# Recurrence: the scan's input product made by GpSimd, the chunks' table passes ahead of a group's first scan

**Profiler page.** How to read it: one execution, slowest core, us unless ns; L and a number is a source line. 1 busy time by engine, 2 the same in 40 slices (tenths; PEclk the granted TensorE clock), 3 DMA queues, 4 the chain that set the end, 5 groups by cost and what they waited for, 6 DMA issues and landing times. The chain is left out here.

```text
span 3301.3 us, 46679 instructions
## 1 busy us (share of the span) xinstructions
PE 3150.3 (95%) x15444; PEld 1824.7 (55%) x15445; DVE 1954.0 (59%) x4751; ACT 1568.3 (48%) x3527; POOL 709.9 (22%) x847
## 2 busy tenths in 40 slices
PE   8899998998999989999998999999999999999999
PEld 4455555555666663333335666665555666666555
DVE  6999996551111146666655887885323777776332
ACT  5666662221222226666664666664222566555221
POOL 1000002650000035555533232231011111112111
PEclk9999999998999999999999999999999999999999
DMA  9800004113111121111101000000001000000000
GB/s 334 289 1 0 1 1 148 38 48 99 44 44 45 46 77 28 29 29 29 26 13 39 10 10 8 11 7 30 0 0 35 9 10 10 8 9 5 13 13 26
DMA packets 114253, 134.09 MB, mean 41 GB/s; under 512 B 14478, under 2 KB 100342, under 8 KB 113786
## 3 DMA queue, kind: packets, MB, share of 16 engines
q1 hardware_dynamic: 106042, 109.54, 10.2%
q0 software_dynamic: 7872, 21.77, 2.1%
q10 hardware_dynamic: 128, 0.10, 0.0%
HBM read 60.30 MB, written 60.83 MB: 37 GB/s over the span
## 5 line engine op out<-in xcount | busy, mean ns | idle before, releaser
L1801 DVE CUSTOM_DVE_ANT_0 sb_win_masked<-ps_win_pss,sb_win_around 128x384 f32<-128x384 f32 (+1 forms) x512 | 256.3, 538 | 178.3 <-PE ps_win_pss L1929 178.2
L2438 PE MATMUL ps_loc_psa<-sb_stk_w,sb_loc_hT 128*128 128x512 f32 x768 | 349.6, 605 | 2.7 <-ACT sb_loc_hT L2194 2.7
L2227 ACT ACTIVATE sb_loc_pr<-ps_loc_psw,sb_loc_nb,sb_loc_sc 128x256 f32<-128x256 f32 x512 | 281.2, 568 | 119.1 <-DVE sb_loc_nb L2359 119.1
L1929 PE MATMUL ps_win_pss<-sb_win_kT,sb_win_q 32*128 32x384 f32 (+1 forms) x1024 | 231.6, 523 | 36.1 <-DVE sb_win_qtok L1801 34.1
L1663 ACT ACTIVATE sb_win_pT<-ps_win_pst 128x512 f32<-128x512 f32 x368 | 199.8, 595 | 126.1 <-PE ps_win_pst L1940 122.7
L2438 PEld LDWEIGHTS ps_loc_psa<-sb_stk_w,sb_loc_hT 128*128 128x128 f32 x768 | 141.7, 191 | 178.7 <-issue 178.7
L749 PE MATMUL ps_rec_psp<-sb_rec_hT,sb_rec_w 128*128 128x512 f32 x512 | 232.3, 597 | 0.8 <-DVE sb_keep_modf L504 0.8
L2675 ACT ACTIVATE sb_mlp_gl<-ps_mlp_ps,sb_stk_col 128x512 f32<-128x512 f32 x96 | 65.9, 687 | 332.1 <-PE ps_mlp_ps L2767 332.0
L2721 DVE SCALAR_TENSOR_TENSOR sb_mlp_hid<-ps_mlp_ps,sb_stk_col,sb_mlp_gl 128x512 f32<-128x512 f32 (+1 forms) x112 | 75.1, 672 | 244.6 <-ACT sb_mlp_gl L2675 244.4
L1940 PE MATMUL ps_win_pst<-sb_win_qm,sb_win_kT 32*128 32x512 f32 x736 | 212.9, 652 | 1.5 <-ACT sb_win_pT L1663 0.8
L2140 POOL TENSOR_TENSOR sb_loc_t<-sb_loc_t 128x512 f32<-128x512 f32 x64 | 81.3, 1270 | 618.4 <-DVE sb_loc_t L2308 618.4
(11 more groups left out here) (355 smaller groups left out, 6637.6 us busy)
## 6 DMA issues: line engine op xcount, KB each, us to landing
sorted_tokens<-sb_rec_blank SPq DMA_DIRECT2D x9, 4224.0 KB, 30.2
sb_exp_rows<-sorted_tokens SPq DMA_DIRECT2D x71, 128.0 KB, 2.0
expert_results<-sb_exp_res SPq DMA_DIRECT2D x71, 128.0 KB, 1.7
sb_moe_w_in<-in_L_ffn_w_in_eDF SPq DMA_DIRECT2D x8, 512.0 KB, 10.7
sb_moe_w_sw<-in_L_ffn_w_swiglu_eDF SPq DMA_DIRECT2D x8, 512.0 KB, 10.7
sb_exp_w_out<-in_L_ffn_w_out_eFD POOLq DMA_DIRECT2D x8, 512.0 KB, 9.3
sb_stk_angles<-in_angles SPq DMA_DIRECT2D x32, 128.0 KB, 3.8
sb_stk_xs_b<-sb_stk_y SPq DMA_DIRECT2D x64, 63.5 KB
```

The costliest lines, as they stand in the source:

```text
L1801: nc.vector.tensor_tensor_reduce(masked[:, pair % 2, j, 0:keys], pss[:, (n + j) % PLAIN, 0:keys], around[:, first:first + keys], 1.0, -3e3 ...
L1929: nc.tensor.matmul(pss[:, n % PLAIN, 0:len(keys) * P], q[rows, u % RINGS, g], kT[rows, keys[0]:keys[-1] + 1].rearrange("p a n -> p (a n)") ...
L2227: e = nc.scalar.activation(pr[:, hf, h], psw[:, hf, h // 2, h % 2 * 256:h % 2 * 256 + 256], ACT.Exp, scale=sc8[:, b, hh:hh + 1], bias=nb[: ...
L2438: t = nc.tensor.matmul(psa[:, c], hT[:, b, k, 1 - k:P + 1 - k], w[:, k, c * 512:(c + 1) * 512], start=(k == 0), stop=(k == KD - 1))
```

**Old kernel.**

| | before |
|---|---|
| time, median of 3 (lowest to highest) | 3305.45 us (3303.79 to 3310.07) |
| profiled execution | 3303.04 us, span 3301.3 us |
| PE busy | 3150.3 us (95%) |
| DVE (VectorE) busy | 1954.0 us (59%) |
| ACT (ScalarE) busy | 1568.3 us (48%) |
| POOL (GpSimd) busy | 709.9 us (22%) |
| of 214 to 470 us: PE, DVE, ACT, POOL busy | 245.5, 242.4, 165.5, 0 us |

**Reference program.**

```python
a_proj, i_proj, v = jnp.split(x @ W_aiv, 3, axis=-1)
a = jax.nn.sigmoid(a_proj + decay_bias)
i = jax.nn.sigmoid(i_proj)
input_signal = jnp.sqrt(jnp.maximum(1.0 - a * a, 1e-08)) * (i * v)
h = _chunked_scan(a, input_signal)      # chunks of 64 tokens
return h @ W_mix + b_mix
...
# _chunked_scan, dc and vc are decay and value by chunk
cum_decay = jnp.exp(jnp.cumsum(jnp.log(jnp.maximum(dc, 1e-10)), axis=2))
weighted = vc / jnp.maximum(cum_decay, 1e-10)
intra_state = cum_decay * jnp.cumsum(weighted, axis=2)
...
states = intra_state + cum_decay * incoming_state[:, :, None, :]
```

**Patch.**

`inputs` moves to GpSimd, which runs it for all 64 steps, one after the other. It waits there also for `s_new` before it writes the states of a buffer again. VectorE waits for GpSimd where it overwrites `q` (two steps behind) and `rv` (one step behind). In VectorE's order `exponents` moves ahead of the first chunk's work, and there `chunk_tables` moves ahead of `recur`.

```diff
--- before.py
+++ after.py
@@ -380,6 +380,20 @@
                 nc.gpsimd.memset(pace[:], 0.0)
                 nc.gpsimd.memset(dec[:], 0.0).then_inc(s_init, 1)
 
+                def inputs(s):
+                    G = s // NG
+                    pool.wait_ge(s_rv, s + 1)
+                    pool.wait_ge(s_ez, s + 1)
+                    if G >= 2:
+
+                        pool.wait_ge(s_mix, (2 * G - 3) * NG + s % NG + 1)
+                        pool.wait_ge(s_new, (G - 1) * CPB)
+                    nc.gpsimd.tensor_tensor(st[:, G % 2, :, s % NG, 1:SLOTS], chunks(rv[:]), chunks(q[:, s % 2]),
+                                            ALU.mult).then_inc(s_wt, 1)
+
+                for s in range(US):
+                    inputs(s)
+
             @block.scalar
             def _(act):
                 def deviation(G):
@@ -552,6 +566,8 @@
                     nc.vector.tensor_scalar(e[:, par, 0], e[:, par, 0], 1e-12, 1e10, ALU.max, ALU.min)
                     nc.vector.tensor_scalar(e[:, par, 1], e[:, par, 1], 1e19, None, ALU.min).then_inc(s_ec, 1)
                     dve.wait_ge(s_ec, s + 1)
+                    if s >= 2:
+                        dve.wait_ge(s_wt, s - 1)
                     nc.vector.scalar_tensor_tensor(out=q[:, par], in0=e[:, par, 0], scalar=2.0, in1=e[:, par, 0],
                                                    op0=ALU.add, op1=ALU.mult).then_inc(s_u, 1)
 
@@ -565,18 +581,10 @@
                 def damped_values(s):
                     dve.wait_ge(s_cum, s + 1)
                     dve.wait_ge(s_v, s + 1)
+                    if s:
+                        dve.wait_ge(s_wt, s)
                     nc.vector.scalar_tensor_tensor(out=chunks(rv[:]), in0=cum[:, s % 2, :, 1:SLOTS], scalar=1.0,
                                                    in1=chunks(psv[:, s % 2]), op0=ALU.min, op1=ALU.mult).then_inc(s_rv, 1)
-
-                def inputs(s):
-                    G = s // NG
-                    dve.wait_ge(s_rv, s + 1)
-                    dve.wait_ge(s_ez, s + 1)
-                    if G >= 2:
-
-                        dve.wait_ge(s_mix, (2 * G - 3) * NG + s % NG + 1)
-                    nc.vector.tensor_tensor(st[:, G % 2, :, s % NG, 1:SLOTS], chunks(rv[:]), chunks(q[:, s % 2]),
-                                            ALU.mult).then_inc(s_wt, 1)
 
                 def exponents(s):
                     par = s % 2
@@ -703,18 +711,16 @@
                         damped_values(s - 1)
                     if chunk and c:
                         carry_new(old_group, c)
-                    if 1 <= s <= US:
-                        inputs(s - 1)
                     if chunk and c:
                         carry(old_group, c)
+                    if s < US:
+                        exponents(s)
                     if chunk and not c:
+                        chunk_tables(old_group)
                         recur(old_group, c)
-                        chunk_tables(old_group)
                         carry_old(old_group, c)
                         carry_new(old_group, c)
                         carry(old_group, c)
-                    if s < US:
-                        exponents(s)
                     if s >= NG + 8 and (s - NG - 8) % 4 == 0:
                         add_half((s - NG - 8) // 4)
                     if s < US and G + 1 < GROUPS:
```

**Forecast.** With VectorE and TensorE both needing 57 us per group of eight recurrence steps, the period was put near 58 us: 2.8 us saved in each of seven groups, about 19 us, giving 3286 us, range 3278 to 3301 us.

**After the run.** Change in run time: +0.97%.

| | before | after |
|---|---|---|
| time, median | 3305.59 us (6 runs, 3300.12 to 3310.07) | 3337.29 us (6 runs, 3334.05 to 3340.10) |
| profiled execution | 3303.04 us, span 3301.3 us | 3337.76 us, span 3336.0 us |
| PE, DVE, ACT, POOL busy | 3150.3, 1954.0, 1568.3, 709.9 us | 3159.1, 1975.9, 1568.1, 795.7 us |

The kernel became slower, by a ratio of 1.0097 with a 95% interval of 1.0084 to 1.0110.

What follows compares the result with a forecast made beforehand.

Steps and rivals of the forecast that it cites:

- VectorE sets the pace: Recurrence, steady part: VectorE hardly idles and sets the period, 7.60 us a step or 60.8 us per eight steps.
- The move takes 0.62 us a step off VectorE: Recurrence steps: input product leaves VectorE, 0.62 us less; carry behind its product costs 0.1 us; need falls to 56.6 us a group.
- TensorE is near: Recurrence: TensorE needs roughly 57 us a group, some 4 us of slack before, so the period becomes near 58 us.
- The 19 us of gain: Recurrence: 2.8 us saved in each of the seven groups behind the first, about 19 us; first group given nothing.
- The new order of passes: A group's first chunk step: exponent and table passes, now ahead of the scan, cover GpSimd's product; no cost was reckoned.
- GpSimd is free here: Recurrence: GpSimd has room for the product, 1.27 us, far below a step, so it should never be waited for long.
- this case, at 3342 us: Recurrence rival: SBUF hindrance stops VectorE 1.27 us a product, net 0.65 us in 56 steps, 36 us; any slower result 0.09.
- Later stages were to keep their time: Stages behind the recurrence: no gain or loss was given to them, nor to the last chunks.

**Why the prediction was wrong.**

The main cause: GpSimd's product and VectorE's instructions with two inputs in SBUF take turns. In nearly every step one instruction of VectorE stood until the product was through, for 1.0 to 1.1 us, where the move had taken only 0.62 us off it. Most often it was the carry, a tiny instruction of 128 x 8. With GpSimd made to fill tiles without reading, and all else as changed, the carry fell from 1.19 to 0.17 us and the kernel from 3337.3 to 3286.5 us. With such a product only added to the kernel before, unused by anyone, that kernel rose by 55 us.

- VectorE sets the pace, at 60.8 us a group: right, and the size 0.6 us low. The 33 steps it was read from are four groups and one short step; a steady group took 61.4 us. VectorE sets the pace after the change too: the group became longer by 2.7 us, with 8.2 us of standing against 5.0 us saved.
- The move takes 0.62 us a step off VectorE and puts about 0.1 us at the carry: near enough. Where GpSimd only filled, the stretch from the damped values to the exponent pass took 0.96 us, against 1.41 us before, a gain of 0.45 us where 0.52 was reckoned.
- TensorE is near, at roughly 57 us a group, and the period would be near 58 us: right for a GpSimd that does not read. Where it only filled, a steady group took 57.9 us, with TensorE busy 63.2 of 64 us. The 19 us of gain were forecast for just that kernel, which gained 18 us; that the two totals lie so close is partly luck. Its recurrence gained more than forecast (its last mix matmul started 22.3 us earlier than in the kernel before), and the stages behind it gave some back, for a cause that stays open.
- The new order of passes costs nothing: right. Alone it took 3305.1 us beside 3304.3 us.
- "GpSimd is free here", its product takes 1.27 us and so is never waited for long: this is the step that failed. The length was right to the hundredth, and no semaphore made VectorE wait for it. But it is not enough that an engine is idle where two of them read SBUF. In the sum the standing of VectorE was put at nothing; it measured 8.2 us a group. The prediction did name this case, at 3342 us and with a chance of 0.09 for any slower time, and took as its price that VectorE stood for the whole 1.27 us in 56 steps. It stood about 1.0 us, and the kernel took 3337 us: the mechanism was on the list, and its weight was wrong. What could have set it were the operands: of VectorE's eleven passes in a chunk step eight have two inputs in SBUF, and only the damped values have one in PSUM. The product is released by the damped values, and what follows these in VectorE's order is the carry and two passes on `q`, each with two inputs in SBUF.
- Later stages were to keep their time. In the two profiles the recurrence accounts for 24.3 of 34.7 us (its last mix matmul starts at 553.9 instead of 529.6 us). Some 6 us more arise at the entry to the routing. There TensorE waited 4.38 us for a small load that GpSimd issues, and the router's matmuls behind it took 6.97 us, against 3.94 us before:

```profile
565.75 6.97 PE L1193 MATMUL ps_route_psg<-sb_route_router,sb_route_hT 128*128 128x8 f32 x32 [4.38 <-DMA sb_route_before<-in_before]
```

GpSimd issued that load 2.8 us behind TensorE's first work of the stage, 0.5 us behind it before. The kernel in which GpSimd only fills and the one with the unused product, in which GpSimd also works up to the end of the recurrence, don't show that delay (0.5 us in both). Its cause stays open. The longer matmuls go with TensorE's clock: the granted clock was 0.50 of full under the 6.97 us, the lower level of 1.2 GHz, and 0.94 under the 3.94 us. They don't need the late load, as with the fills they took 6.41 us at 0.56 without it. The remaining 4.6 us, in the stages behind, can't be told from the difference between two executions of one kernel, which is up to 10 us (3300.1 to 3310.1 us).

**What to carry to other kernels.**

Before work moves from VectorE to GpSimd, look at what VectorE will run in that moment, by its operands. Beside a GpSimd product that reads SBUF, VectorE instructions with two inputs in SBUF stood still here, even one of eight elements a partition. One with one of its two inputs in PSUM ran on, and so did a pass on statistics with a single input; but a tensor-with-constant pass from SBUF to SBUF, with a single input too, stood still. In a kernel that VectorE paces the move pays only if GpSimd's time falls beside instructions that run on, or if VectorE stands for less than the time taken off it: here it stood for 1.0 us and was relieved of 0.62 us. To price a move ahead of writing it, add the same GpSimd instruction to the old kernel, unused: that one run showed 55 us of cost against at most 64 x 0.62 = 40 us of gain.

**What the runs showed of the hardware.**

- The turns are whole instructions, in both directions. A carry of 128 x 8 took 1.19 us under a GpSimd product of 1.27 us, and where such a product was added to the kernel before it took 1.77 us behind a VectorE product that had begun 0.04 us earlier.
- The profile counts the standing as busy time: VectorE's rose from 1954.0 to 1975.9 us with 64 instructions less, and no wait is shown for it. What gives it away is a short instruction that has become long and ends with GpSimd's (315.78 and 315.75 us).
- What GpSimd does matters as much as what VectorE does: two fills of 128 x 512, 0.99 us together, left VectorE's two-input passes at 0.17 and 0.68 us, but held a tensor-with-constant pass to 0.57 us instead of 0.19.
- A wait of TensorE cost more than its length. Its timeline in the kernel after:

```profile
296.42 0.89 PE L796 MATMUL ps_rec_pst<-sb_keep_ident,sb_rec_oT 128*128 128x128 f32 x4 [5.12 <-ACT sb_rec_oT L457]
297.10 3.38 PE L755 MATMUL ps_rec_psv<-sb_rec_hT,sb_rec_w 128*128 128x512 f32 x4
300.32 3.60 PE L755 MATMUL ps_rec_psp<-sb_rec_hT,sb_rec_w 128*128 128x512 f32 x8
```

It stood for 5.12 us, and the next four matmuls, for the values (the first row of L755), then took 3.22 us from start to start, where they take 1.72 us elsewhere (327.83 to 329.55 us). The granted clock was 0.53 of full in these 3.22 us, near the lower of its two levels, 1.2 GHz in place of 2.4, and 1.00 in the 3.43 us behind them. Such stretches are not new with the change: in the kernel before, four such matmuls took 3.18 us behind a stop of 2.50 us, at a granted clock of 0.54 (284.87 to 288.05 us). In the kernel in which GpSimd only fills, TensorE hardly stopped, and the clock was 1.00 from 214 to 470 us.
